# A fused attention and expert block on 8 cores: first scores ahead of the second keys, a halved spread load, shared sums moved off VectorE, and new orders

## The chip, the cores and the metric

One Trainium2 chip, all 8 cores, each with one eighth of the batch and with copies of all weights. The metric is device microseconds of the slowest core. TensorE is called PE here, VectorE DVE, ScalarE ACT, GpSimd POOL, and SyncE, which issues all DMAs, SP.

## The reference, cut to what matters

```python
def reference(x, ctx, g_xattn, g_ffn, w_router, w_gate, w_up, w_down, w_sh_gate, w_sh_up, w_sh_down, w_sh_expert_gate):
    # x, ctx: 64 sequences of 64 tokens, width 256; 16 heads of 16; fp32
    h = x + tanh(g_xattn) * causal_attention(layernorm(x), ctx, ctx)
    t = layernorm(h)
    probs = softmax(t @ w_router)                      # 16 experts
    combine = top 4 of probs, divided by their sum, 0 elsewhere
    moe = sum_e ((silu(t @ w_gate[e]) * (t @ w_up[e])) * combine[:, e]) @ w_down[e]      # 128 wide
    shared = (silu(t @ w_sh_gate) * (t @ w_sh_up)) @ w_sh_down                           # 704 wide
    return h + tanh(g_ffn) * (moe + sigmoid(t @ w_sh_expert_gate) * shared)
```

## The kernel before, in words

A core has 512 tokens: 4 **pairs** of sequences (128 tokens each), and 2 **groups** of two pairs (256 tokens). Attention goes by pairs 0 to 3, the expert part by groups. The order of the work on each engine is written out by hand in `ORDER` (lines 57 to 108): a list of `step:number` for PE, SP, Pool, ACT and DVE, which the loops at the end of each engine's block walk through. An engine does its list strictly in order; semaphores hold each step until its inputs are there. So a step that waits holds up everything behind it in its own list.

**Attention of pair p.** `flatten:p` (L622, ACT) lays out the context, PE turns it (`keys:p`, L1003), ACT (L633) and for pair 0 also DVE (L801) write it to `k_block`. Pairs 2 and 3 load their keys ready-made. DVE normalizes (`norm1`, L777 on; `center1`), PE turns the queries (`queries`, L1012), ACT copies them (`query_copy`, L641), PE makes `score` (L1034). Then, for each half of the heads: DVE masks and takes the maximum (`mask0`, `mask1`; L814, L818), POOL subtracts it (`shift0`, `shift1`; L560), ACT takes `exp` (L662), PE turns the result (`turn`, L1049), ACT copies it (`turned`, L669), PE multiplies with the values (`value`, L1062), DVE scales (`scale`, L828, L831). DVE adds the residual and starts the second norm (`residual`, L843 on), POOL takes the root (`root2`, L552), DVE makes a shift (`center2`, L852), ACT applies it (L656), PE turns it (`project`, L1072), ACT copies it twice (`hidden_in`, L678, L679), and DVE (pairs 0, 1; L859) or POOL (pairs 2, 3; L591) makes the low part `x2t_lo`. `route:p` (L1083) makes the logits; DVE picks the top 4 (`choose`, L871 to L879), ACT takes `exp` (`route_exp`, L685), DVE combines (`combine`, L888 to L901), ACT divides (`divide`, L693), PE turns the result (`weigh`, L1089) and ACT copies it (`weigh`, L699). `route:1` also waits for that last copy of pair 0 (L1080).

**Expert part.** There are 22 chunks of 128 hidden columns: 6 shared (the last one 64 wide) and 16 experts. Everything is fp32 split in a high and a low part, so that each product is three matmuls (`three`, L993 to L997). The 32 steps n are: shared chunks and experts 0 to 3 for group 0 (n = 0 to 9), experts 4 to 15 for both groups at once (n = 10 to 21, the wide steps), experts 0 to 3 for group 1 (22 to 25), and the shared chunks for group 1 (26 to 31). A step n is `gate_up:n` on PE (12 matmuls), `tanh:n` (ACT, L723), `gated:n` (DVE, L913 and L917), for experts a multiplication with the routing weights (`weigh:n`, POOL, L572), `hi:n` (ACT, L734), `lo:n` (DVE, L413), and `down:n` on PE, which adds to sums in PSUM. `weights:c` loads chunk c (SP, L451), rounds it (ACT, L710), and makes its low parts: `wgu_lo` (L403; on POOL for chunks 0, 3, 6 and 9, else on DVE) and `wd_lo` (L580, POOL). `gate_up:0` needs `x2t_lo` of pairs 0 and 1. `gate_up:3` writes the bank of step 0 and so needs `lo:0`.

**Routing weights.** `combine:g` stores the routing weights of a group to DRAM (L461), `spread:k` loads those of four experts and one group back, repeated over the 128 partitions (L474, 512 KB). `SPREAD_LOADS` gives their order; number 2 is that of experts 4 to 7 for group 1, the last thing that the first wide step (`weigh:10` on POOL) needs.

**Sums.** `sums:0` (`add_sums`, L925 to L939, DVE) adds gate times the shared sum of group 0 to `resid`, and frees its bank for `down:6`; `sums:1` to `sums:3` do the rest, and `y` stores the result (L480). `warm` (L1152) issues matmuls without use to keep PE busy at the places in `WARM`.

## Time and profile before

| | us |
|---|---|
| median of 3 runs (lowest, highest) | 139.09 (138.56, 139.44) |
| the profiled execution, device time | 139.74 |
| its span, first to last instruction of the slowest core (core 0) | 138.0 |
| the other cores' spans | 134.0 to 137.7 |

The device time of the profiled execution is 1.74 us more than its span. A line of a timeline reads: start in us, length in us, engine, line, operation, output<-inputs, shape, count, and in brackets the idle time of the engine before it and what ended it.

### The profile page before, as it was taken

How to read it: one execution, taken by the hardware profiler on the slowest of the kernel's cores; microseconds unless marked ns; L12 is line 12 of the kernel's file. 1: busy time of each engine (PE TensorE's matmuls, PEld its weight loads, DVE VectorE, ACT ScalarE, POOL GpSimd, SP SyncE). 2: the span in 40 equal slices, each digit the busy share in tenths (PEclk: the TensorE clock that was granted, in tenths of full speed). 3: DMA queues.
4: the chain of work that ended last, by engine and by line, in shares of the span. 5: the costliest groups of instructions: out<-in, count | busy, mean ns of one | idle time of the engine just before them, and what ended most of it. 6: DMA issues, size and time to landing. Idle time of an engine off the chain costs nothing.

```text
span 138.0 us, 2677 instructions; the slowest of 8 cores (134.0 to 138.0 us)
## 1 busy us (share of the span) xinstructions
PE 126.0 (91%) x942; PEld 106.9 (77%) x944; DVE 101.6 (74%) x255; ACT 68.5 (50%) x149; POOL 65.5 (47%) x81
## 2 busy tenths in 40 slices
PE   6958998989959999999998699999999999999991
PEld 2433665789748979978885598898898999999991
DVE  2527888997999999966651867999948275496962
ACT  4464797748764886753111663176324242343030
POOL 4613673979922957240007937954430947240000
PEclk9985699999999999999999999999999999999999
DMA  4897599950289968403589230900040000000202
GB/s 114 188 320 188 132 286 292 197 147 7 15 223 171 306 248 233 123 27 66 62 139 343 83 119 3 296 6 0 5 152 0 0 0 2 5 0 0 78 0 76
DMA packets 10717, 16.05 MB, mean 116 GB/s; under 512 B 1136, under 2 KB 7504, under 8 KB 10704
## 3 DMA queue, kind: packets, MB, share of 16 engines
q1 hardware_dynamic: 10704, 15.88, 43.7%
q8 instruction: 7, 0.11, 0.3%
q14 instruction: 6, 0.05, 0.1%
HBM read 15.32 MB, written 0.56 MB: 115 GB/s over the span
## 4 chain that ended last, share of the span: by engine, by line
PE 55%; DVE 19%; issue 12%; POOL 5%; DMA 4%; ACT 2%; SPq 1%; DVEq 0%; POOLq 0%; ACTq 0%
PE ffn_ps L995 10%; PE ffn_ps L996 9%; PE ffn_ps L997 9%; PE att_ps L995 7%; PE att_ps L997 7%; PE att_ps L996 7%; DMA v_raw<-in_values 4%; DVE wgu_lo L403 3%; POOL act L572 3%; PE att_ps L1034 2%; DVE act L913 2%; DVE stats L777 1%; DVE act L917 1%; PE att_ps L1049 1%; DVE scores L814 1%
## 5 line engine op out<-in xcount | busy, mean ns | idle before, releaser
L572 POOL TENSOR_TENSOR act<-act,spread 128x512 f32<-128x512 f32 (+1 forms) x20 | 23.6, 1189 | 32.8 <-DVE act L917 19.7
L995 PE MATMUL ffn_ps<-x2t_hi,w_hi 128*128 128x256 f32 (+1 forms) x86 | 27.7, 322 | 0.4 <-DVE x2t_lo L859 0.4
L996 PE MATMUL ffn_ps<-x2t_lo,w_hi 128*128 128x256 f32 (+1 forms) x86 | 26.9, 313 | 0.0
L997 PE MATMUL ffn_ps<-x2t_hi,wgu_lo 128*128 128x256 f32 (+1 forms) x86 | 26.9, 313 | 0.0
L413 DVE TENSOR_TENSOR h_lo<-act,h_hi 128x512 fp32r<-128x512 f32 (+2 forms) x22 | 17.3, 798 | 11.9 <-ACT h_hi L734 11.9
L734 ACT ACTIVATE h_hi<-act 128x512 fp32r<-128x512 f32 (+2 forms) x22 | 11.1, 520 | 22.8 <-POOL act L572 19.4
L580 POOL TENSOR_TENSOR wd_lo<-raw,w_hi 128x256 fp32r<-128x256 f32 (+1 forms) x22 | 17.8, 830 | 4.4 <-ACT w_hi L710 4.4
L710 ACT ACTIVATE w_hi<-raw 128x768 fp32r<-128x768 f32 x21 | 17.3, 844 | 1.9 <-PE att_ps L997 1.8
L995 PE MATMUL ffn_ps<-w_hi,h_hi 128*128 128x256 f32 (+1 forms) x50 | 15.0, 300 | 3.4 <-DVE h_lo L413 2.9
L995 PEld LDWEIGHTS ffn_ps<-x2t_hi,w_hi 128*128 128x128 f32 x86 | 16.2, 188 | 2.1 <-issue 0.9
L997 PEld LDWEIGHTS ffn_ps<-x2t_hi,wgu_lo 128*128 128x128 f32 x86 | 16.2, 188 | 1.0
L996 PEld LDWEIGHTS ffn_ps<-x2t_lo,w_hi 128*128 128x128 f32 x86 | 16.2, 188 | 1.0
L723 ACT ACTIVATE act<-ffn_ps 128x256 f32<-128x256 f32 (+2 forms) x24 | 10.7, 452 | 12.1 <-PE ffn_ps L997 8.0
L403 DVE TENSOR_TENSOR wgu_lo<-raw,w_hi 128x512 fp32r<-128x512 f32 (+1 forms) x18 | 15.7, 884 | 1.2 <-ACT w_hi L710 1.1
L913 DVE SCALAR_TENSOR_TENSOR act<-act,ffn_ps 128x256 f32<-128x256 f32 (+2 forms) x24 | 12.1, 505 | 4.7 <-ACT act L723 4.7
L996 PE MATMUL ffn_ps<-wd_lo,h_hi 128*128 128x256 f32 (+1 forms) x50 | 14.1, 282 | 0.0
L997 PE MATMUL ffn_ps<-w_hi,h_lo 128*128 128x256 f32 (+1 forms) x50 | 14.0, 280 | 0.0
L995 PE MATMUL att_ps<-x2t_hi,w_hi 128*128 128x512 f32 (+1 forms) x38 | 13.4, 353 | 0.0
L996 PE MATMUL att_ps<-x2t_lo,w_hi 128*128 128x512 f32 (+1 forms) x38 | 13.4, 353 | 0.0
L997 PE MATMUL att_ps<-x2t_hi,wgu_lo 128*128 128x512 f32 (+1 forms) x38 | 13.4, 352 | 0.0
L995 PEld LDWEIGHTS ffn_ps<-w_hi,h_hi 128*128 128x128 f32 (+1 forms) x50 | 9.4, 187 | 4.8 <-issue 3.5
L560 POOL TENSOR_TENSOR probs<-scores,row_max 128x512 f32<-128x512 f32 x8 | 8.7, 1084 | 7.7 <-DVE row_max L818 7.6
(135 smaller groups left out, 267.8 us busy)
## 6 DMA issues: line engine op xcount, KB each, us to landing
raw<-in_weights SPq DMA_DIRECT2D x21, 384.0 KB, 7.3
spread<-combine_rows SPq DMA_DIRECT2D x8, 512.0 KB, 7.4
v_raw<-in_values SPq DMA_DIRECT2D x4, 264.0 KB, 5.9
k_block<-in_keys SPq DMA_DIRECT2D x8, 128.0 KB, 5.4
resid<-in_x SPq DMA_DIRECT2D x4, 128.0 KB, 5.2
out<-resid SPq DMA_DIRECT2D x4, 128.0 KB, 1.8
raw<-in_last_gate_up SPq DMA_DIRECT2D x1, 128.0 KB, 5.3
raw<-in_last_down SPq DMA_DIRECT2D x1, 64.0 KB, 5.7
```

Source lines behind the costliest of these rows:

```text
L403: return engine.tensor_tensor(wgu_lo[:, at, 0:width], raw[:, i % STAGING, 0:width], wgu_hi[:, at, 0:width].bitcast(f32), ALU.subtract)
L413: return engine.tensor_tensor(hidden(h_lo, n, where), product(n, where), hidden(h_hi, n, where).bitcast(f32), ALU.subtract)
L560: nc.gpsimd.tensor_tensor(probs[:, part, :], scores[:, part, :], row_max[:, part].unsqueeze(2).broadcast_to([128, HEADS // 2, SEQ]), ALU.s ...
L572: nc.gpsimd.tensor_tensor(values, values, weight, ALU.mult).then_inc(weighted, 1)
L580: nc.gpsimd.tensor_tensor(wd_lo[0:n, at, :], raw[0:n, slot, CHUNK_WIDTH:], wd_hi[0:n, at, :].bitcast(f32), ALU.subtract).then_inc(wd_lo_ma ...
L710: nc.scalar.activation(w_hi[:, at, :], raw[:, slot, :], ACT.Copy).then_inc(w_hi_made, 1)
L723: nc.scalar.activation(hidden(act, n), gate_and_up(n)[0], ACT.Tanh, scale=0.5)\
L734: nc.scalar.activation(hidden(h_hi, n, where), product(n, where), ACT.Copy)\
L913: nc.vector.scalar_tensor_tensor(out=hidden(act, n, where), in0=hidden(act, n, where), scalar=1.0, in1=gate[:, where], op0=ALU.add, op1=AL ...
L995: nc.tensor.matmul(out_ap, a_hi, b_hi, start=first, stop=False, skip_group_check=True)
L996: nc.tensor.matmul(out_ap, a_hi, b_lo, start=False, stop=False, skip_group_check=True)
L997: return nc.tensor.matmul(out_ap, a_lo, b_hi, start=False, stop=last, skip_group_check=True)
```

## The change

1. On PE, `score:0` is done ahead of `keys:1`, and ACT copies the queries ahead of flattening and writing the second keys. Four warming matmuls follow `keys:1`.
2. Spread load 2 is issued as two halves (two experts each), the first on a semaphore of its own, and SP waits until both have landed before it issues anything else. `weigh:10` and `weigh:11` need the first half alone.
3. `sums:0` is done by ACT (scaled copies from PSUM to a new buffer `shared_part`) and one POOL addition, instead of two DVE instructions. `down:6` waits for ACT's copies.
4. All five lists of `ORDER` are new.

```diff
+HALVED = 2
...
 ORDER = {
     "PE":
-        "keys:0 queries:0 keys:1 score:0 queries:1 score:1 turn0:0 turn1:0 value0:0 value1:0 turn0:1 turn1:1 "
-        "value0:1 value1:1 project:0 queries:2 score:2 route:0 project:1 gate_up:0 weigh:0 gate_up:1 route:1 "
-        "gate_up:2 gate_up:3 weigh:1 turn0:2 turn1:2 value0:2 queries:3 value1:2 down:0 down:1 score:3 "
-        "gate_up:4 project:2 gate_up:5 gate_up:6 route:2 down:2 down:3 down:4 weigh:2 turn0:3 turn1:3 "
-        "value0:3 value1:3 gate_up:7 down:5 gate_up:8 gate_up:9 project:3 down:6 down:7 route:3 gate_up:10 "
-        "weigh:3 down:8 gate_up:11 down:9 gate_up:12 gate_up:13 gate_up:14 down:10 down:11 down:12 gate_up:15 "
+        "keys:0 queries:0 score:0 queries:1 keys:1 score:1 turn0:0 turn1:0 value0:0 value1:0 turn0:1 turn1:1 "
+        "value0:1 value1:1 queries:2 project:0 score:2 route:0 project:1 gate_up:0 weigh:0 route:1 gate_up:1 "
+        "gate_up:2 weigh:1 turn0:2 turn1:2 value0:2 value1:2 queries:3 gate_up:3 down:0 score:3 down:1 "
+        "project:2 gate_up:4 route:2 down:2 gate_up:5 gate_up:6 weigh:2 turn0:3 down:3 turn1:3 value0:3 "
+        "value1:3 gate_up:7 gate_up:8 gate_up:9 project:3 down:4 down:5 route:3 gate_up:10 down:6 down:7 "
+        "weigh:3 down:8 down:9 gate_up:11 gate_up:12 gate_up:13 gate_up:14 down:10 down:11 down:12 gate_up:15 "
...
     "SP":
-        "load_keys:2 weights:4 weights:5 load_values:2 weights:6 weights:7 load_values:3 load_keys:3 "
-        "weights:8 weights:9 combine:0 weights:10 weights:11 spread:0 weights:12 weights:13 weights:14 "
-        "weights:15 weights:16 weights:17 weights:18 spread:1 combine:1 weights:19 spread:2 spread:3 spread:4 "
-        "weights:20 weights:21 spread:5 spread:6 spread:7 y:0 y:1",
+        "load_keys:2 load_values:2 load_values:3 weights:4 weights:5 load_keys:3 weights:6 weights:7 "
+        "weights:8 combine:0 weights:9 weights:10 spread:0 spread:1 weights:11 weights:12 weights:13 "
+        "weights:14 weights:15 weights:16 weights:17 weights:18 combine:1 spread:2 spread:3 spread:4 spread:5 "
+        "weights:19 spread:6 weights:20 weights:21 spread:7 y:0 y:1",
     "Pool":
-        "pack:0 root1:1 shift0:0 shift1:0 shift0:1 shift1:1 pack:1 root1:2 root2:0 root1:3 root2:1 weights:0 "
-        "weights:1 weights:2 shift0:2 shift1:2 weights:3 weights:4 pack:2 weights:5 pack:3 weights:6 "
+        "pack:0 root1:1 shift0:0 shift1:0 shift0:1 pack:1 shift1:1 root1:2 root2:0 root1:3 root2:1 weights:0 "
+        "weights:1 pack:2 shift1:2 shift0:2 weights:2 weights:3 pack:3 weights:4 weights:5 root2:2 weights:6 "
...
     "ACT":
-        "flatten:0 keys:0 flatten:1 gates:0 query_copy:0 keys:1 weights:0 query_copy:1 exp0:0 weights:1 "
-        "exp1:0 turned0:0 turned1:0 exp0:1 weights:2 exp1:1 turned0:1 turned1:1 weights:3 center2:0 center1:2 "
-        "hidden_in:0 query_copy:2 weights:4 center2:1 weights:5 hidden_in:1 route_exp:0 divide:0 center1:3 "
-        "tanh:0 weigh:0 hi:0 exp0:2 route_exp:1 tanh:1 weights:6 divide:1 tanh:2 exp1:2 weigh:1 tanh:3 "
+        "flatten:0 keys:0 query_copy:0 flatten:1 query_copy:1 keys:1 exp0:0 gates:0 weights:0 exp1:0 "
+        "turned0:0 turned1:0 exp0:1 exp1:1 turned0:1 turned1:1 center1:2 weights:1 center2:0 query_copy:2 "
+        "hidden_in:0 center2:1 weights:2 hidden_in:1 route_exp:0 weights:3 weights:4 divide:0 center1:3 "
+        "weigh:0 weights:5 exp1:2 route_exp:1 exp0:2 tanh:0 tanh:1 divide:1 tanh:2 weigh:1 turned0:2 "
...
     "DVE":
-        "norm1:0 center1:0 norm1:1 keys:0 center1:1 mask0:0 mask1:0 mask0:1 mask1:1 weights:1 gates:0 "
-        "scale0:0 scale1:0 norm1:2 residual:0 norm1:3 center1:2 center2:0 scale1:1 scale0:1 residual:1 "
-        "hidden_in:0 weights:2 center2:1 mask0:2 choose:0 hidden_in:1 combine:0 center1:3 mask1:2 gated:0 "
-        "choose:1 lo:0 combine:1 gated:1 gated:2 weights:4 gated:3 scale0:2 lo:1 scale1:2 lo:2 residual:2 "
+        "norm1:0 center1:0 norm1:1 keys:0 center1:1 mask0:0 mask1:0 mask0:1 mask1:1 norm1:2 norm1:3 scale0:0 "
+        "scale1:0 center1:2 residual:0 scale0:1 scale1:1 center2:0 residual:1 weights:1 center1:3 hidden_in:0 "
+        "gates:0 center2:1 mask1:2 choose:0 hidden_in:1 combine:0 mask0:2 weights:2 choose:1 weights:4 "
+        "combine:1 gated:0 gated:1 gated:2 scale0:2 lo:0 scale1:2 lo:1 residual:2 lo:2 weights:5 center2:2 "
...
-WARM = {"start": 9, "keys": (0, 0), "queries": (2, 0), "score": (0, 1), "turn1": (0, 1), "value1": (0, 5),
+WARM = {"start": 9, "keys": (0, 4), "queries": (2, 0), "score": (0, 1), "turn1": (0, 1), "value1": (0, 5),
...
+    count = sum(q % 2 == quad % 2 for q, g in SPREAD_LOADS[:last + 1])
+    return count - (last == HALVED and i < QUAD // 2)
...
+                width = QUAD // 2 if k == HALVED else QUAD
+                for i in range(0, QUAD, width):
+                    rows = combine_dram[quad * QUAD + i:quad * QUAD + i + width, g, :]
+                    sp.dma_start(spread[:, slot, g, i:i + width, :],
+                                 rows.unsqueeze(0).broadcast_to([128, width, GROUP]))\
+                        .then_inc(half_spread if k == HALVED and i == 0 else spread_loaded[slot], 16)
+                if k == HALVED:
+                    sp.wait_ge(half_spread, 16)
+                    sp.wait_ge(spread_loaded[slot], 16 * spreads_loaded(quad, (g,), QUAD - 1))
...
+            def add_shared():
+
+                pool.wait_ge(sums_scaled, GROUP_PAIRS)
+                nc.gpsimd.tensor_tensor(resid[:, 0:GROUP_PAIRS, :], resid[:, 0:GROUP_PAIRS, :], shared_part[:, :, :],
+                                        ALU.add).then_inc(shared_added, GROUP_PAIRS)
...
+            def scale_shared():
+
+                for p in range(GROUP_PAIRS):
+                    sc.wait_ge(down_done, done(SHARED_CHUNKS - 1, p))
+                    sc.wait_ge(gate_made, p + 1)
+                    nc.scalar.activation(shared_part[:, p, :], sums_ps[0][p], ACT.Copy,
+                                         scale=shared_gate[:, p:p + 1]).then_inc(sums_scaled, 1)
...
                 if n == SHARED_CHUNKS:
-                    te.wait_ge(sums_added, GROUP_PAIRS)
+                    te.wait_ge(sums_scaled, GROUP_PAIRS)
```

In the rest of the lists: ACT does its `sums:0` after `weights:11`, POOL its `sums:0` between `weigh:17` and `weights:17`; PE's second half moves some `down` steps past `gate_up` steps (the ones next to each other keep their order); and DVE does `sums:2` right ahead of `sums:3`, behind the last `lo:31`, where it stood ahead of `lo:29`.

## Rows read from the trace of the kernel before

**Rows 1.** The page, busy time of the engines over the span, and in 40 slices.
```profile
PE 126.0 (91%) x942; PEld 106.9 (77%) x944; DVE 101.6 (74%) x255; ACT 68.5 (50%) x149; POOL 65.5 (47%) x81
...
PE   6958998989959999999998699999999999999991
```
**Rows 2.** Timeline of core 0, PE: the first gate_up and the three later stalls.
```profile
28.16 0.36 PE L995 MATMUL ffn_ps<-x2t_hi,w_hi 128*128 128x256 f32 x1 [0.37 <-DVE x2t_lo L859]
...
40.11 0.36 PE L995 MATMUL ffn_ps<-w_hi,h_hi 128*128 128x256 f32 x1 [1.44 <-DVE h_lo L413]
...
76.68 0.36 PE L995 MATMUL ffn_ps<-w_hi,h_hi 128*128 128x256 f32 x1 [1.45 <-DVE h_lo L413]
...
78.87 0.39 PE L995 MATMUL ffn_ps<-w_hi,h_hi 128*128 128x256 f32 x1 [0.53 <-POOL wd_lo L580]
```
**Rows 3.** Core 2 (DVE's keys, first gate_up, last sum) and core 5 (last sum).
```profile
7.30 0.88 DVE L801 TENSOR_SCALAR k_block<-att_ps,key_side 128x256 f32<-128x256 f32 x2 [0.52 <-PE att_ps L1003]
...
27.85 0.36 PE L995 MATMUL ffn_ps<-x2t_hi,w_hi 128*128 128x256 f32 x1 [0.37 <-DVE x2t_lo L859]
...
135.03 0.48 DVE L936 SCALAR_TENSOR_TENSOR resid<-att_ps,shared_gate,resid 128x256 f32<-128x256 f32 x1
...
134.10 0.47 DVE L936 SCALAR_TENSOR_TENSOR resid<-att_ps,shared_gate,resid 128x256 f32<-128x256 f32 x1
```
**Rows 4.** Core 5, PE by stretches: length, busy (count), granted clock, DMA share, GB/s.
```profile
38.00:42.00 4.00, 3.82 (x25) 0.57 0.77 202
```
**Rows 5.** Timeline of core 0 from the first keys to the first gate_up.
```profile
6.60 0.87 DVE L801 TENSOR_SCALAR k_block<-att_ps,key_side 128x256 f32<-128x256 f32 x2
8.43 0.66 PE L1003 MATMUL ffn_ps<-ident,v_flat 128*128 128x128 f32 x4 [1.75 <-ACT v_flat L622]
8.96 1.57 ACT L633 ACTIVATE k_block<-ffn_ps,key_side 128x256 f32<-128x256 f32 x4 [0.23 <-PE ffn_ps L1003]
9.01 1.89 PE L1034 MATMUL att_ps<-k_block,q_t 64*64 64x256 f32 x16
10.99 0.72 DVE L814 COPY_PREDICATED scores<-causal,att_ps 128x512 f32<-128x512 uint8 x1 [3.21 <-PE att_ps L1034]
16.23 0.69 DVE L818 TENSOR_REDUCE row_max<-scores 128x8 f32<-128x512 f32 x1
24.24 1.11 PE L1034 MATMUL att_ps<-k_block,q_t 64*64 64x256 f32 x16 [0.47 <-ACT q_t L641]
```
**Rows 6.** Timeline of core 0, DVE: weights:4; and POOL in the same stretch.
```profile
35.26 3.15 DVE L403 TENSOR_TENSOR wgu_lo<-raw,w_hi 128x512 fp32r<-128x512 f32 x1
35.34 0.61 POOL L545 COPY v_block<-v_raw 128x512 f32<-128x512 f32 x1
35.91 1.26 POOL L403 TENSOR_TENSOR wgu_lo<-raw,w_hi 128x512 fp32r<-128x512 f32 x1
37.14 0.72 POOL L580 TENSOR_TENSOR wd_lo<-raw,w_hi 128x256 fp32r<-128x256 f32 x1
```
**Rows 7.** Core 0, DVE later; core 7's weights:4; and ACT's weight roundings in the costliest groups.
```profile
87.52 1.77 DVE L413 TENSOR_TENSOR h_lo<-act,h_hi 128x512 fp32r<-128x512 f32 x1
...
34.34 0.69 DVE L403 TENSOR_TENSOR wgu_lo<-raw,w_hi 128x512 fp32r<-128x512 f32 x1
...
L710 ACT ACTIVATE w_hi<-raw 128x768 fp32r<-128x768 f32 x21 | 17.3, 844 | 1.9 <-PE att_ps L997 1.8
```
**Rows 8.** Core 0: the spread load and its user; all spread loads' time to landing.
```profile
66.39 1.47 SPq L474 DMA_DIRECT2D spread<-combine_rows  x3
...
73.47 1.29 POOL L572 TENSOR_TENSOR act<-act,spread 128x512 f32<-128x512 f32 x1 [13.09 <-DMA spread<-combine_rows]
...
DMA to landing us min/median/max: 4.0/7.4/9.0
```
**Rows 9.** Core 0, DVE: the shared sums of group 0, and the last sums.
```profile
54.75 0.86 DVE L936 SCALAR_TENSOR_TENSOR resid<-ffn_ps,shared_gate,resid 128x256 f32<-128x256 f32 x2
...
134.91 0.48 DVE L936 SCALAR_TENSOR_TENSOR resid<-ffn_ps,shared_gate,resid 128x256 f32<-128x256 f32 x1 [1.23 <-PE ffn_ps L997]
```

More of the change, by code:

```diff
@@ L178, in quad_of, with spreads_loaded @@
     return (STEPS[n][0] - SHARED_CHUNKS) // QUAD
-def spreads_loaded(quad, groups):
+def spreads_loaded(quad, groups, i):
     last = max(SPREAD_LOADS.index((quad, g)) for g in groups)
-    return sum(q % 2 == quad % 2 for q, g in SPREAD_LOADS[:last + 1])
+    count = sum(q % 2 == quad % 2 for q, g in SPREAD_LOADS[:last + 1])
+    return count - (last == HALVED and i < QUAD // 2)
 def lo_count(i):
@@ L371, in flamingo_block @@
                              "hi_ready", "lo_ready", "lo_pool", "down_done"))
-        half_made2, gate_made, sums_added = (sem(n) for n in ("half_made2", "gate_made", "sums_added"))
+        half_made2, gate_made, sums_scaled, shared_added, sums_added = (sem(n) for n in (
+            "half_made2", "gate_made", "sums_scaled", "shared_added", "sums_added"))
         def after(eng, semaphore, count):
@@ L472, in load_spread @@
                                                             if not is_shared(n) and quad_of(n) == used)))
-                rows = combine_dram[quad * QUAD:(quad + 1) * QUAD, g, :]
-                sp.dma_start(spread[:, slot, g, :, :], rows.unsqueeze(0).broadcast_to([128, QUAD, GROUP]))\
-                    .then_inc(spread_loaded[slot], 16)
+                width = QUAD // 2 if k == HALVED else QUAD
[7 more added lines that the diff above has]
+                    sp.wait_ge(spread_loaded[slot], 16 * spreads_loaded(quad, (g,), QUAD - 1))
             def store_y(g):
                 for p in range(GROUP_PAIRS * g, GROUP_PAIRS * (g + 1)):
-                    sp.wait_ge(sums_added, GROUP_PAIRS + p + 1 if g == 0 else 2 * GROUP_PAIRS + p + 1)
+                    sp.wait_ge(sums_added, p + 1 if g == 0 else GROUP_PAIRS + p + 1)
                     sp.dma_start(out[p * PAIR:(p + 1) * PAIR, :], resid[:, p, :]).then_inc(y_stored, 16)
@@ L567, in weigh @@
                 (c, groups), slot = STEPS[n], quad_of(n) % 2
-                pool.wait_ge(spread_loaded[slot], 16 * spreads_loaded(quad_of(n), groups))
+                i = (c - SHARED_CHUNKS) % QUAD
+                pool.wait_ge(spread_loaded[slot], 16 * spreads_loaded(quad_of(n), groups, i))
+                if n == FIRST:
+                    pool.wait_ge(half_spread, 16)
                 pool.wait_ge(upped, n + 1)
-                weight = spread[:, slot, groups[0]:groups[-1] + 1, (c - SHARED_CHUNKS) % QUAD, :]
+                weight = spread[:, slot, groups[0]:groups[-1] + 1, i, :]
                 values = hidden(act, n).rearrange("p (g t) -> p g t", g=len(groups))
@@ L614, in _ @@
                     hidden_lo(n)
+                if step == "sums":
+                    add_shared()
         @block.scalar
@@ L770, in _ @@
                     hidden_hi(n)
+                if step == "sums":
+                    scale_shared()
         @block.vector
@@ L933, in add_sums @@
                         ve.wait_ge(gate_made, pair + 1)
-                    if k in (1, 3):
-                        ve.wait_ge(sums_added, GROUP_PAIRS * k)
+                    if k == 1:
+                        ve.wait_ge(shared_added, GROUP_PAIRS)
+                    if k == 3:
+                        ve.wait_ge(sums_added, 2 * GROUP_PAIRS)
                     nc.vector.scalar_tensor_tensor(
@@ L986, in _ @@
                     hidden_lo(n)
-                if step == "sums":
+                if step == "sums" and n > 0:
                     add_sums(n)
```

6 lines of the change are left out of this document (4 added, 2 removed), and 47 rows, old and new, of the table ORDER.

## The prediction

> **What bounds the kernel now.** I read the page's shares and slices first. The reader is to see PE busy 91% of the span, with nearly all slices from the ninth on at 9, and DVE second at 74% [rows 1]. So the time is a start, then a long stretch that PE's matmuls fill, then a short end. PE's waits show where it is not full: after the first `gate_up` at 28.16 us only three stalls of some size stand, 1.44 us at 40.11, 1.45 us at 76.68 and 0.53 us at 78.87 [rows 2]. From 78.87 to the end of the matmuls there is none. The metric is the slowest core, so the cores' timelines come next. Core 0 adds its last sum at 135.31 (the two of the tail are 0.40 apart) [rows 9], core 2 at 135.03, core 5 at 134.10 [rows 3]. Core 5's granted clock is 0.57 from 38 to 42 us, so the lower level, 1.2 GHz, for most of that time, right behind its own form of the first stall [rows 4]; that costs 4 x 0.43 = 1.7 us. A gain must therefore come at the start, at the two stalls, or from that clock. Engines off the path give nothing.
>
> **Start (parts 1 and 4).** Before, `keys:1` stands ahead of `score:0` and waits for the second context: PE idles 1.75 us, `score:0` starts at 9.01, and DVE's first mask at 10.99 [rows 5]. In the new order `score:0` needs only the first keys. DVE writes them until 7.47 (6.60 + 0.87), ACT copies the queries meanwhile. So S, the new start of `score:0`, is 7.6 on core 0. On core 2 DVE's keys end at 8.18 [rows 3], S = 8.3, the latest of the cores.
> The pair-1 chain then sets the pace. `score:0` takes 1.11 us at the full clock [rows 5] (1.89 at the lower one, as at 9.01), `queries:1` and `keys:1` about 1.0, ACT writes the second keys in 1.57: `score:1` starts at S + 1.1 + 1.0 + 1.6 + 0.1 = S + 3.8. The mask starts some 1.23 after a score starts at full clock, and a pair's two masks take half of 16.92 - 10.99 = 5.93, at most 3.0, and 2.73 where DVE never waits (0.72 + 0.04 + 0.69, less the overlap, per half). The last maximum ends at S + 3.8 + 1.23 + 2.73 = S + 7.8. It ended at 16.92 on core 0. From there to `gate_up:0` DVE is nearly full: 28.16 - 16.92 = 11.2 before. The new list drops `weights:2` (0.6 to 0.7) from that stretch and adds a shift of 0.1, so 10.65. `gate_up:0` comes at S + 18.45: core 0 at 26.05 (2.1 earlier), core 2 at 26.75 (1.1 earlier than 27.85). On a core that had no late data the two orders tie, since `keys:1` now waits for `score:0`; there (core 5) I take 0.2. Bounds for the slowest core: 0 (the tie) to 2.1. I take core 2's 1.1.
> SP moves `load_keys:2` forward with `score:0`, and `weights:4` behind two value loads. ACT needs chunk 4 only after `hidden_in:1`, some 8 us after its issue, so that is hidden; uncovered it would cost about 1.
>
> **Middle, the stall at 40 us.** It comes from DVE. `weights:4` takes 3.15 us there instead of 0.69, and its last 0.6 us begin only when POOL's unbroken run of a copy and two subtractions ends at 37.86 [rows 6]. On core 7 DVE came first and took 0.69 [rows 7]. The new order puts `gate_up:3` behind the values, so that PE has 1.4 us more to do before `down:0`, and `score:3` before `down:1`. That covers the 1.44. But new waits come in. Counting from `gate_up:0` = T: ACT now rounds chunks 3 and 4 (2 x 0.84, [rows 7]) ahead of `divide:0`, so `weigh:0` on PE waits until T + 1.9 instead of T + 1.5. `route:1` follows at once, ahead of `gate_up:1`, and waits for ACT's division (0.3), centre (0.6) and copy (0.27), my estimate from rows of the same steps: T + 2.7. PE idles 1.2 us that `gate_up:1` covered before. `route:2` waits about 0.6, because POOL does `weights:6` and `weights:7` (2.7 us) ahead of `hidden_in:2`; small waits add 0.3. Old 1.44 and 0.4 of small ones go, 2.1 come: net +0.3. Bounds: -1.4 to +1.8.
>
> The SBUF page of the Trainium skill ("SBUF — State Buffer", Who interferes with whom) says that a VectorE instruction with two SBUF inputs and a GpSimd instruction that reads SBUF exclude each other, and that the one that starts first blocks the other for its whole length. By that rule `weights:4` would have waited for one POOL instruction, at most 1.3 us; the row shows that it waited through three. This speaks against the new order, and is the first rival below.
>
> **The spread load (part 2).** On core 0 the load is issued at 66.39 with two others behind it; POOL's first wide step starts at 73.47, 7.1 us later [rows 8]. PE wants `down:10` at 75.23 and gets it at 76.68, and 0.53 more is lost at 78.87 [rows 2]. A wide step needs 3.2 us from POOL's start to `down:10`, so the load must land about 1.5 us earlier. The fastest spread load took 4.0 us [rows 8]. Half of one, with nothing behind it, should take 3 to 4, and is no longer preceded by `weights:19`: 3 us earlier, twice what is needed. The order of PE up to `down:10` has the same work before it, so both stalls go: -2.0 where they were (cores 0 and 2), -1.3 on core 5, 0 on the cores that had none. Queued behind SP's new wait are spread loads 3 to 5 and `weights:19`; their users come over 10 us later. Bounds: -2.0 to 0.
>
> **Shared sums (part 3).** DVE loses 0.86 us [rows 9]; ACT gains two copies of 0.4, POOL one 128x512 addition of 1.3 to 1.7. PE's `down:6` now waits for ACT, but `route:3` and `gate_up:10` (3 us) stand between. POOL's part stands ahead of `weights:17`, with some 2 us to spare before `down:17`. DVE is not the bound there: 0 (bounds -0.4 to +0.5).
>
> **Tail.** `sums:2` (0.88) moves into DVE's idle 1.23 us ahead of the last sums [rows 9]: 0. PE's second half has the same matmuls, and no wait that I can find: 0 to +1.
>
> **Sum.** Core 2: 135.03 - 1.1 + 0.3 - 2.0 = 132.2. Core 5, if its clock falls again: 134.10 - 0.2 + 0.3 - 1.3 = 132.9. The slowest core is then core 5, 2.4 us before the old 135.31. The profiled execution took 139.74, 0.65 above the median of the runs shown, 139.09. So 137.3 by the profiled one, and 136.7 by the median.
>
> **Rivals.**
> *DVE is locked out (0.18).* `weights:4` now stands right behind `choose:1`, at T + 4.2, ahead of `combine:1`, all the `gated` steps and `lo:0`. POOL at that time runs `weights:2`, `weights:3`, `pack:3`, `weights:4`, `weights:5` without a wait between: 0.72 + 2.0 + 0.6 + 0.72 + 0.72, until about T + 8.3. If DVE is held to the end of the run, as at 35.26 [rows 6], everything behind it comes 4.1 us later, `weigh:1` on PE with it. That gives 136.7 + 4.1 = 140.8, slower than before; it decides from 2.4 us of such waiting. For it: all cores but core 7 have a row of some 3.1 us there. Against: at 87.52 DVE waited for one POOL instruction alone and took 1.77 [rows 7], and so by the page's rule the cost would be 0 to 1.3.
> *The load was not the cause, or half of it is no faster (0.15).* Then the 2.0 stays on core 2: 135.03 - 1.1 + 0.3 = 134.2, or 138.0. For it: no row says how much of the 7.1 us is latency, which half the size leaves as it is. Against: the 4.0 us of the fastest full one.
> *More goes (0.15).* Without the 40 us stall core 5 keeps its clock (131.2), and if `route:1` finds its input early, core 2 has 131.0: 4.3 less, 134.8.
>
> **How the numbers follow.** The forecast, 136.7, has 0.52; its own spread is about 1 us either way. A measurement tells about 1% from no change: faster is under 137.7, slower over 140.5. Faster: most of 0.52, the 0.15, and a third of the second rival, 0.66. Slower: the lock-out with 3.8 us or more, or with a clock that falls behind it, 0.14. Within 1%: 0.20. The range goes from 134.4 to 140.4.
>
> **What would show it.** Right: `score:0` at about 7.6 to 8.3 and the first `gate_up` at or before 26.8 on every core; `route:1` waiting about 1.2 us; no stall at `down:1`; POOL's first 128x512 step no later than 43 us after the first `gate_up`, and no stall at `down:10`. Wrong: a DVE L403 row over 2 us near T + 4 with PE idle behind it, a first `gate_up` at 27 or later on a core with S at 8.3, or PE stalls behind 80 us, which I take to be none.

## The result, and the profile after

| | before | after |
|---|---|---|
| median of 4 runs each (lowest, highest), us | 139.11 (138.56, 139.44) | 137.72 (137.16, 137.88) |
| the profiled execution, us | 139.74 | 137.88 |
| its slowest core's span (core 0 both times), us | 138.0 | 136.1 |

The ratio is 0.9883, 95% interval 0.9846 to 0.9919: 1.2% faster, by the text's bound of 1% just past "no change" (the two medians alone are 1.0% apart). The forecast of 136.7 was 1.0 us too low. All ratios here and below leave out executions over 1.5% above the fastest of the same kernel, and those in which one half of the cores was slowed. In each of the four runs of the kernel after, the slowest core was the one with the lowest granted clock (0.975 or 0.987).

The kernel after has new line numbers: L1029 to L1031 are the three matmuls (L995 to L997 before), L1068 is `score`, L1117 `route`, L408 DVE's and POOL's `wgu_lo` (L403), L418 `lo` (L413), L594 `wd_lo` (L580), L586 POOL's `weigh` (L572), L970 the last sums (L936), L481 the spread loads (L474).

Timelines of PE in the kernel after. The first five rows are core 0, the last three core 2; they answer to [rows 2, 5].

```profile
8.54 2.00 PE L1068 MATMUL att_ps<-k_block,q_t 64*64 64x256 f32 x16
27.65 0.35 PE L1029 MATMUL ffn_ps<-x2t_hi,w_hi 128*128 128x256 f32 x1 [0.59 <-DVE x2t_lo L891]
28.43 0.41 PE L1030 MATMUL ffn_ps<-x2t_lo,w_hi 128*128 128x256 f32 x1
28.64 0.41 PE L1031 MATMUL ffn_ps<-x2t_hi,wgu_lo 128*128 128x256 f32 x1
31.00 0.74 PE L1117 MATMUL att_ps<-w_route,x2t 128*128 128x17 f32 x4 [0.45 <-ACT combine_t L721]
...
7.70 1.11 PE L1068 MATMUL att_ps<-k_block,q_t 64*64 64x256 f32 x16 [0.41 <-ACT q_t L663]
25.76 0.36 PE L1029 MATMUL ffn_ps<-x2t_hi,w_hi 128*128 128x256 f32 x1 [0.57 <-DVE x2t_lo L891]
76.54 0.36 PE L1029 MATMUL ffn_ps<-w_hi,h_hi 128*128 128x256 f32 x1 [1.30 <-DVE h_lo L418]
```

The reader is to see four things. `score:0` starts earlier (9.01 before on core 0), but on core 0 it takes 2.00 us and on core 2 1.11. The 1.44 us stall of [rows 2] at 40.11 is gone and a wait of 0.45 at `route:1` has come. On core 0 the first `gate_up`'s matmuls start 0.21 us apart (28.43, 28.64); on core 2 they start 0.12 apart (26.08, 26.20). And core 2 has a stall of 1.30 us at `down:12`, where before the stalls stood at `down:10` and behind it.

Core 0 by stretches: length, busy time (count) of PE, PEld, DVE, ACT, POOL, granted clock, DMA share, GB/s.

```profile
28.00:30.00 2.00, 2.00 (x12) 2.00 (x11) 1.93 (x5) 1.41 (x3) 0.76 (x2) 0.50 0.83 330
```

0.50 is the lower level, 1.2 GHz. Ahead of it PE had waited 0.59 us.

The last sums, DVE of core 0 and of core 5, answer to [rows 3, 9]:

```profile
133.44 0.47 DVE L970 SCALAR_TENSOR_TENSOR resid<-att_ps,shared_gate,resid 128x256 f32<-128x256 f32 x1
...
129.93 0.47 DVE L970 SCALAR_TENSOR_TENSOR resid<-att_ps,shared_gate,resid 128x256 f32<-128x256 f32 x1
```

I use two numbers for each core from here on: G, the start of the first `gate_up`, and D, the distance from there to the start of the last sum. Core 0 has D = 133.44 - 27.65 = 105.79.

| core | 0 | 1 | 2 | 3 | 4 | 5 | 6 | 7 |
|---|---|---|---|---|---|---|---|---|
| G before | 28.16 | 26.49 | 27.85 | 27.09 | 26.15 | 26.23 | 26.14 | 27.25 |
| G after | 27.65 | 26.00 | 25.76 | 26.00 | 26.28 | 25.96 | 27.21 | 25.72 |
| D before | 107.15 | 106.12 | 107.18 | 104.66 | 105.69 | 107.87 | 108.34 | 104.04 |
| D after | 105.79 | 104.00 | 106.17 | 106.05 | 105.09 | 103.97 | 104.53 | 104.10 |

The mean G falls by 0.60 (26.92 to 26.32). D has a floor that several cores share, since they run the same list with the same durations: 104.0 after. Before, core 3, which had the 40 us stall and no other, shows 104.66. (Core 7 has 104.04 without it, with 0.52 lost at `down:12`: its DVE came ahead of POOL, [rows 7].) What a core has above its floor is a late load or a fallen clock.

The load, in the timelines of SP and POOL of core 7 and then core 2 (the first SP row of four loads starts with the first half), answers to [rows 8]:

```profile
62.92 4.77 SPq L481 DMA_DIRECT2D spread<-combine_rows  x4
66.17 2.55 POOL L586 TENSOR_TENSOR act<-act,spread 128x512 f32<-128x512 f32 x2 [9.55 <-DMA spread<-combine_rows]
...
63.35 7.76 SPq L481 DMA_DIRECT2D spread<-combine_rows  x4
68.38 2.55 POOL L586 TENSOR_TENSOR act<-act,spread 128x512 f32<-128x512 f32 x2 [11.67 <-DMA spread<-combine_rows]
70.89 2.33 POOL L594 TENSOR_TENSOR wd_lo<-raw,w_hi 128x256 fp32r<-128x256 f32 x2
73.19 1.28 POOL L586 TENSOR_TENSOR act<-act,spread 128x512 f32<-128x512 f32 x1
```

From the issue to POOL's first wide step it is 3.25 us on core 7 and 5.03 on core 2; over the cores 3.3 to 5.0, where before it was 4.5 to 8.3. On core 2 POOL then does 2.33 us of `wd_lo` ahead of the third wide step, and `down:12` stalls.

### The profile page after: what moved, and what is told of

The parts are those of the page before. It is cut to its first block, busy times and chain, and to the rows that moved or that the text cites. A ratio compares the mean times of both kernels' runs of the same rounds, so it can differ in the third digit from the quotient of the medians.

```text
span 136.1 us, 2689 instructions; the slowest of 8 cores (132.5 to 136.1 us)
## 1 busy us (share of the span) xinstructions
PE 126.0 (93%) x946; PEld 107.6 (79%) x948; DVE 99.3 (73%) x253; ACT 68.8 (50%) x151; POOL 67.7 (50%) x82
## 4 chain that ended last, share of the span: by engine, by line
PE 65%; DVE 12%; DMA 8%; POOL 4%; issue 4%; ACT 4%; DVEq 0%; SPq 0%; ACTq 0%; POOLq 0%
PE ffn_ps L1029 12%; PE ffn_ps L1031 11%; PE ffn_ps L1030 11%; PE att_ps L1029 7%; PE att_ps L1031 7%; PE att_ps L1030 7%; DMA v_raw<-in_values 3%; PE att_ps L1068 3%; DVE scores L846 3%; POOL act L586 3%; DMA combine_rows<-combine_t 3%; DMA spread<-combine_rows 2%; PE att_ps L1096 1%; POOL wd_lo L594 1%; ACT k_block L655 1%
## 5 line engine op out<-in xcount | busy, mean ns | idle before, releaser
L586 POOL TENSOR_TENSOR act<-act,spread 128x512 f32<-128x512 f32 (+1 forms) x20 | 23.6, 1184 | 27.8 <-DVE act L949 17.7
L1029 PE MATMUL ffn_ps<-x2t_hi,w_hi 128*128 128x256 f32 (+1 forms) x86 | 27.9, 324 | 0.8 <-DVE x2t_lo L891 0.6
L1031 PE MATMUL ffn_ps<-x2t_hi,wgu_lo 128*128 128x256 f32 (+1 forms) x86 | 27.4, 319 | 0.0
L1030 PE MATMUL ffn_ps<-x2t_lo,w_hi 128*128 128x256 f32 (+1 forms) x86 | 27.4, 318 | 0.0
L418 DVE TENSOR_TENSOR h_lo<-act,h_hi 128x512 fp32r<-128x512 f32 (+2 forms) x22 | 16.9, 781 | 9.6 <-ACT h_hi L764 9.5
L594 POOL TENSOR_TENSOR wd_lo<-raw,w_hi 128x256 fp32r<-128x256 f32 (+1 forms) x22 | 18.5, 859 | 0.0
L1029 PEld LDWEIGHTS ffn_ps<-x2t_hi,w_hi 128*128 128x128 f32 x86 | 16.6, 193 | 2.3 <-issue 1.3
L1031 PEld LDWEIGHTS ffn_ps<-x2t_hi,wgu_lo 128*128 128x128 f32 x86 | 16.7, 194 | 1.0
L1029 PE MATMUL ffn_ps<-w_hi,h_hi 128*128 128x256 f32 (+1 forms) x50 | 14.8, 297 | 0.0
L408 DVE TENSOR_TENSOR wgu_lo<-raw,w_hi 128x512 fp32r<-128x512 f32 (+1 forms) x18 | 14.0, 807 | 0.7 <-ACT w_hi L732 0.7
L1031 PE MATMUL ffn_ps<-w_hi,h_lo 128*128 128x256 f32 (+1 forms) x50 | 14.1, 281 | 0.0
L1029 PE MATMUL att_ps<-x2t_hi,w_hi 128*128 128x512 f32 (+1 forms) x38 | 13.5, 356 | 0.2 <-DVE wgu_lo L408 0.2
L1031 PE MATMUL att_ps<-x2t_hi,wgu_lo 128*128 128x512 f32 (+1 forms) x38 | 13.4, 352 | 0.0
L563 POOL TENSOR_TENSOR rstd<-rstd,minus_half 128x1 f32<-128x1 f32 x8 | 4.7, 597 | 15.0 <-DVE rstd L813 15.0
```

Source lines behind the costliest of these rows:

```text
L408: return engine.tensor_tensor(wgu_lo[:, at, 0:width], raw[:, i % STAGING, 0:width], wgu_hi[:, at, 0:width].bitcast(f32), ALU.subtract)
L418: return engine.tensor_tensor(hidden(h_lo, n, where), product(n, where), hidden(h_hi, n, where).bitcast(f32), ALU.subtract)
L586: nc.gpsimd.tensor_tensor(values, values, weight, ALU.mult).then_inc(weighted, 1)
L594: nc.gpsimd.tensor_tensor(wd_lo[0:n, at, :], raw[0:n, slot, CHUNK_WIDTH:], wd_hi[0:n, at, :].bitcast(f32), ALU.subtract).then_inc(wd_lo_ma ...
L1029: nc.tensor.matmul(out_ap, a_hi, b_hi, start=first, stop=False, skip_group_check=True)
L1030: nc.tensor.matmul(out_ap, a_hi, b_lo, start=False, stop=False, skip_group_check=True)
```

## The experiments

All ratios are to the kernel before on the same chip. The theory before the first runs: start, stall at 40 us and spread load each give their part, and nothing gives it back.

### One part at a time, on the kernel before

**Start alone.**

```diff
-PE  keys:0 queries:0 keys:1 score:0 queries:1 score:1
+PE  keys:0 queries:0 score:0 queries:1 keys:1 score:1
-ACT flatten:0 keys:0 flatten:1 gates:0 query_copy:0 keys:1 weights:0 query_copy:1 exp0:0 weights:1
+ACT flatten:0 keys:0 query_copy:0 flatten:1 query_copy:1 keys:1 exp0:0 gates:0 weights:0 weights:1
-WARM "keys": (0, 0)
+WARM "keys": (0, 4)
```

> The kernel before, with only part 1 of the change: PE does keys:0, queries:0, score:0, queries:1, keys:1, score:1; ACT copies the queries ahead of the second keys; four warming matmuls follow keys:1; all the rest of the orders as before. Theory (the start brings about 1.1 us by itself, and nothing gives it back): score:0 at 7.6 to 8.3 on cores at the full clock, the first gate_up 0.6 to 1.5 us earlier on the average of the cores, the stalls behind 38 us as before, 1.4 each, and the time 138.0 to 138.5. Rival (the start is worth nothing alone, since DVE is nearly full from the last maximum to the first gate_up and the orders of DVE were rewritten too): score:0 earlier, the first gate_up within 0.3 us of before, time 139.1.

Measured: ratio 0.9991 (0.9954 to 1.0028). `score:0` came at 7.5 to 8.8 instead of 8.3 to 9.4, and the mean G was 26.90 against 26.92. The rival holds. The timeline of DVE on core 3 shows where it went:

```profile
11.21 0.69 DVE L818 TENSOR_REDUCE row_max<-scores 128x8 f32<-128x512 f32 x1
12.56 0.74 DVE L814 COPY_PREDICATED scores<-causal,ffn_ps 128x512 f32<-128x512 uint8 x1 [0.66 <-PE ffn_ps L1034]
```

Before, DVE goes from pair 0's last maximum to pair 1's first mask with no pause. Now it idles 0.66 us there, for `score:1`, which had to wait for the later second keys. At the full clock G stood 17.85 us behind `score:0` before (cores 3 to 6: 17.84 to 17.86), and stands 18.55 behind it here. `score:0` is 0.8 us earlier on the mean, and 0.7 of it is given back at once; half-rate scores on three cores (1.89 to 1.98 us) take the rest. Cores 5 and 6 show something else: there DVE's `weights:4` took 0.68, no stall stands at 40 us, and D is 103.14 and 103.09.

**Spread load alone.** The code of part 2 and

```diff
-SP  combine:1 weights:19 spread:2
+SP  combine:1 spread:2 weights:19
```

> The kernel before, with only part 2: spread load 2 in two halves, SP waiting for both, and spread:2 ahead of weights:19. Theory (the wide steps began late because of this load): the first 128x512 step on POOL no more than 43 us after the first gate_up, no stall at down:10, 1.3 to 2.0 us less on the cores that had both stalls, time 137.3 to 137.9. Rival (the load's fixed part is most of it, or POOL's order behind it stalls down:12 just as well): a stall of over 1 us stays at 75 to 79 us on most cores, and the time is within 0.5 us of 139.1.

Measured: ratio 0.9862 (0.9807 to 0.9917), 137.59 us. No core has a stall at `down:10` to `down:12`, and six of the eight have D between 104.65 and 104.67. This one part gives as much as the whole change. (It holds three edits: the halving, SP's wait and the place ahead of `weights:19`.)

**DVE's step alone.**

```diff
-DVE choose:1 lo:0 combine:1 gated:1 gated:2 weights:4 gated:3
+DVE choose:1 weights:4 lo:0 combine:1 gated:1 gated:2 gated:3
```

> The kernel before, with one DVE step moved: weights:4 stands right behind choose:1, as in the kernel after. Theory (the 1.44 us stall at 40 us is the 3.15 us of this one DVE instruction, and where it meets POOL decides how long it waits): the instruction takes 0.7 to 1.3 us at the new place, the stall at down:1 is 0.3 or less, and the time is 1.0 to 1.5 us less, 137.6 to 138.1. Rival (DVE is starved wherever POOL works without a pause, and the stall went in the kernel after only because PE had more to do ahead of down:0 and down:1): the row stays at 2.5 us or more, PE idles behind it, and the time is 139.1 or more.

Measured: ratio 0.9982 (0.9936 to 1.0027). DVE's step took 0.75 to 0.77 us on every core, and the stall at `down:1` went; PE waits 0.54 to 0.57 at `gate_up:3` instead. Core 0, without a late load, has D = 131.23 - 27.46 = 103.77, 0.9 below 104.66. But the time did not follow. The PE timeline of core 1 has the longest of the stalls at `down:10`:

```profile
74.92 0.36 PE L995 MATMUL ffn_ps<-w_hi,h_hi 128*128 128x256 f32 x1 [1.94 <-DVE h_lo L413]
```

Five of the cores have a stall of 0.4 to 1.94 there, where the largest before was 1.51. My reading is that a core that comes to `down:10` earlier waits longer for the same load. This profile alone does not show it, since the run with only part 1 has a stall of up to 2.13 there and the next run one of 1.76, both without this gain; the run with load and DVE's step together, below, speaks for it.

**The copy in POOL's run.**

```diff
-Pool weights:4 pack:2 weights:5 pack:3 weights:6
+Pool weights:4 pack:2 pack:3 weights:5 weights:6
```

> The kernel before, with one POOL step moved: pack:3 stands ahead of weights:5 instead of behind it, so POOL's run around DVE's weights:4 has the same instructions in another order, and no copy stands next to be started while DVE waits. Theory (the copy, a POOL instruction with one input, is what DVE doesn't get past): the DVE instruction takes 0.7 to 1.4 us, and the stall at 40 us goes. Rival (the kind of the POOL instruction doesn't matter, only that the next one is queued): 2.5 us or more, stall of 1.4 as before.

Measured: a single execution, 138.54 us. DVE's row stays at 3.14 to 3.16 on all eight cores. Core 0, DVE and then POOL:

```profile
34.04 3.14 DVE L403 TENSOR_TENSOR wgu_lo<-raw,w_hi 128x512 fp32r<-128x512 f32 x1
...
34.00 0.72 POOL L580 TENSOR_TENSOR wd_lo<-raw,w_hi 64x256 fp32r<-64x256 f32 x1
34.68 1.26 POOL L403 TENSOR_TENSOR wgu_lo<-raw,w_hi 128x512 fp32r<-128x512 f32 x1
35.91 0.72 POOL L580 TENSOR_TENSOR wd_lo<-raw,w_hi 128x256 fp32r<-128x256 f32 x1
```

DVE ends 0.55 us behind the third subtraction, with no copy between. The copy is not the cause; what is stays open.

### Undoing one part of the kernel after

**Whole load.** `HALVED` off, the waits on `half_spread` gone, the new orders kept.

> The kernel after, with part 2 undone: spread load 2 is one load again, nothing waits on SP behind it, and the first wide step waits for it; orders as in the kernel after. Theory (the two part experiments leave part 2 as what carries the gain): POOL's first 128x512 step comes 1.5 to 3 us later on most cores, the last sum 1 to 2 us later on those, and the time is 138.7 to 139.6. Rival (the new orders, with the load issued ahead of weights:19, would carry it without the halving): first wide step within 1 us of the kernel after, time 137.5 to 138.2.

Measured: ratio 1.0054 (1.0011 to 1.0098), slower than the kernel before. The PE timeline of core 5:

```profile
75.44 0.39 PE L1027 MATMUL ffn_ps<-w_hi,h_hi 128*128 128x256 f32 x1 [2.10 <-POOL wd_lo L592]
...
79.84 0.36 PE L1027 MATMUL ffn_ps<-w_hi,h_hi 128*128 128x256 f32 x1 [1.29 <-DVE h_lo L418]
```

Four cores took 5.8 to 7.6 us from the issue to POOL's first wide step, the others 4.0 to 4.4, and those four lose 0.8 to 2.6 at `down:10` and then 1.3 at `down:12`. The new orders need the early load more than the old ones: the mean G is 26.16 here against 26.92, and POOL does `weights:10` and `weights:11` only behind `weigh:11`. The first row names POOL's `wd_lo` as what ended the wait: `down:10` itself now waits for `weights:10` behind two wide steps, 3.7 us behind POOL's start (75.44 - 71.74) where it was 3.2 before. Both the halving and SP's wait are gone here; the next one takes away the wait alone.

**Halved, but not alone.**

```diff
-                if k == HALVED:
-                    sp.wait_ge(half_spread, 16)
-                    sp.wait_ge(spread_loaded[slot], 16 * spreads_loaded(quad, (g,), QUAD - 1))
```

> The kernel after, with SP's wait behind the two halves taken away, so that spread loads 3 to 5 and weights:19 are queued right behind them. Theory (the halved load is early because nothing shares the 16 DMA engines with it): from issue to POOL's first wide step 4.5 to 7 us instead of 3.3 to 5.0, stalls of over 1 us at 74 to 79 us on most cores, time 138.5 to 139.5. Rival (the halving and the semaphore of its own are enough, as the first half is ahead in the queues): 3.3 to 5.0 us as in the kernel after, time 137.5 to 138.0.

Measured: ratio 0.9981 (0.9938 to 1.0023). From the issue to POOL's first wide step: 5.76, 3.37, 4.43, 6.15, 3.57, 5.87, 5.86, 3.48 us. Four of the cores came late again; SP and POOL of core 3:

```profile
64.55 1.95 SPq L481 DMA_DIRECT2D spread<-combine_rows  x4
...
70.70 2.56 POOL L583 TENSOR_TENSOR act<-act,spread 128x512 f32<-128x512 f32 x2 [12.55 <-DMA spread<-combine_rows]
```

So the wait on SP carries most of the gain. The halving without it is at most a small gain: this ratio and that of the run with the whole load have overlapping intervals. A whole load with the wait was not run, so what the halving adds to the wait is open.

Why the wait helps is not what I expected. All cores had the same loads queued behind the first half, and cores 1, 4 and 7 still took 3.37 to 3.57, as in the kernel after. A queue that is full behind it does not by itself make a load late. Core 7 and then core 3 in the 2 us that begin 1.5 us behind the issue, with the DMA share and the GB/s at the end of each row:

```profile
64.99:66.99 2.00, 2.00 (x10) 1.65 (x9) 1.05 (x2) 0.16 (x1) 0.02 (x1) 1.00 0.96 262
66.05:68.05 2.00, 2.00 (x11) 1.61 (x10) 1.23 (x2) 0.00 (x0) 0.00 (x0) 1.00 0.32 67
```

Core 7's DMA engines were 96% busy and moved 262 GB/s, core 3's only 32% and 67. The late cores also come in a pattern. Take the cores as neighbours, 0 and 1, 2 and 3, 4 and 5, 6 and 7: over the executions that count of this run and of the run before it, 64 of 68 such pairs have exactly one core with a span over 135.6 us. Other ways to pair the cores (0 with 2, 0 with 3, 0 with 4, and so on) give 26, 42 and 32. In the kernel after, the two latest loads (5.03 and 4.90) are those of cores 2 and 3. So which core is late depends on its neighbour, and SP's wait, which every core does, holds back the neighbour's loads as well as its own. That the neighbour's loads are the cause is argued, not shown: it would take a run with the wait on one core of each pair alone.

The Trainium skill ("DMA: Bandwidth & Descriptors", Queues, rings and completion order) says that each DMA engine takes a queue's descriptors in the order of the ring. Cores 1, 4 and 7 agree with that; the four late cores do not show whose loads held them up.

**Shared sums back on DVE.**

```diff
-DVE gated:9 lo:6 choose:3          ACT weights:11 sums:0 weights:12      Pool weigh:17 sums:0 weights:17
+DVE gated:9 lo:6 sums:0 choose:3   ACT weights:11 weights:12             Pool weigh:17 weights:17
```

> The kernel after, with part 3 undone: the shared sums of pairs 0 and 1 are two DVE instructions again, behind lo:6 on DVE, and ACT's copies and POOL's addition are gone; down:6 waits for DVE. Theory (DVE isn't the bound there, so that moving 0.86 us off it is worth nothing): the distance from the first gate_up to the last sum stays at 104.0 on the cores with no clock fall and an early load, and the time is within 0.4 us of the kernel after, 137.3 to 138.1. Rival (DVE was late there and h_lo is what down:6 to down:9 wait for): new PE waits of over 0.3 us between 60 and 75 us, time 0.5 or more longer, 138.2 or more.

Measured: ratio 0.9866 (0.9777 to 0.9954), 137.81 us. Core 3 has D = 129.85 - 25.85 = 104.00, the floor of the kernel after to the hundredth, and no PE wait over 0.1 us stands between 50 and 75 us. No gain of part 3 is to be seen, in the trace or in the time.

**`route:1` back.**

```diff
-PE  weigh:0 route:1 gate_up:1
+PE  weigh:0 gate_up:1 route:1
```

> The kernel after, with one PE step moved back: route:1 stands behind gate_up:1. Theory (PE's waits for the first routing weights, 0.45 us at route:1 and what weigh:0 waits, are pure loss in the new order, since gate_up:1 could cover them): no PE wait of over 0.3 us between the first gate_up and 32 us, the distance from first gate_up to last sum 103.4 to 103.6 instead of 104.0, time 137.0 to 137.4. Rival (the routing chain behind route:1 is then 1 us later, and down:0, the values of pair 2 or the first wide step wait for it in turn): the distance stays at 104.0 or more, and the wait comes back between 33 and 48 us or at 75 us.

Measured: ratio 0.9948 (0.9905 to 0.9992), and 0.65% more than the kernel after by the two ratios. The rival holds, and with a larger price than the text had. PE and DVE of core 2:

```profile
32.65 0.28 PE L1123 MATMUL att_ps<-ident,combine 128*16 128x128 f32 x1 [1.93 <-ACT combine L715]
...
30.03 1.65 DVE L408 TENSOR_TENSOR wgu_lo<-raw,w_hi 128x512 fp32r<-128x512 f32 x1
```

`choose:1` comes later, DVE's `weights:4` meets another POOL step and takes 1.65 us, and `weigh:1` on PE waits 1.93 for the division: D is 105.2 to 105.6 on the cores with no other loss. On cores 0, 3, 4 and 6 the clock is at its lower level for part of the stretch right behind that wait (0.50 to 0.62 from 34 to 36 us), and D is 106.1 to 107.3. The 0.45 us at `route:1` is the smaller price.

### Towards a better one

**`wd_lo` early.**

```diff
-Pool weigh:9 weigh:10 weigh:11 weights:10 weights:11 weigh:12
+Pool weigh:9 weights:10 weights:11 weigh:10 weigh:11 weigh:12
```

> The kernel after, with POOL's weights:10 and weights:11 ahead of weigh:10 instead of behind weigh:11. POOL idles 11.7 us there on core 2, waiting for the spread load. Theory (the 1.30 us stall at down:12 on the cores whose half load landed after 5 us is POOL's 2.33 us of these two steps ahead of weigh:12): that stall goes or falls below 0.3 on every core, the distance from first gate_up to last sum is 104.0 to 104.3 on all cores with no clock fall, and the time 137.2 to 137.6, since the slowest core is one with a clock fall in some runs. Rival (down:12 waits for the second half of the load or for the hidden values): the stall stays at 1 us or more on cores with a landing of 5 us.

Measured: ratio 0.9811 (0.9723 to 0.9900), 137.07 us. No core has a stall at 74 to 79 us. The half loads took 3.2 to 4.4 us here; at 4.44 core 6 has none, where core 4 of the kernel after had 0.51 at 4.14. A load of 5.0 us did not come up here. POOL of core 1, where three wide steps now run in a row:

```profile
68.53 4.25 POOL L586 TENSOR_TENSOR act<-act,spread 128x512 f32<-128x512 f32 x3 [8.49 <-DMA spread<-combine_rows]
```

Cores 0, 1, 6 and 7 have D = 103.98 to 104.02. So POOL's order made the stall of core 4. For the loads of cores 2 and 3 the next run, which keeps this order, has the nearest case: 4.83 us on its core 5, no stall, and D = 103.98. The intervals of this ratio and of that of the kernel after overlap, so that the better time is likely and not shown.

**And 12 warming matmuls.** `"start": 9` becomes `12`, in the kernel above.

> The kernel after with weights:10 and weights:11 early on POOL (the run before this one of that kind) and, in addition, 12 warming matmuls at the start of PE instead of 9. Theory (cores that idle 0.65 to 2.1 us ahead of the first keys run these and often score:0 at half rate, 1.97 us instead of 1.11, and are the slowest): no PE idle of over 0.5 us ahead of the first keys on most cores, score:0 takes 1.11 us on at least seven cores, the first gate_up stands 18.1 us behind score:0 there, and the time is 136.3 to 136.8 against 137.1. Rival (the fall of the clock is not set by that idle time, or three more matmuls delay the keys as much as they save): as many cores with a half-rate score:0 as before, and a time of 137.0 to 137.6.

Measured: ratio 0.9675 (0.9568 to 0.9781), 136.73 us. The ratio rests on the two shortest of four executions, 135.21 and 135.86. The others took 137.59 and 137.75, each with one core at a mean clock of 0.975. The medians of all executions, 136.73 against 140.34, give 0.974. In the kernel above five of the eight cores took 1.59 to 2.00 us for `score:0`; here all eight take 1.11. First the kernel above on core 1, then this one on core 2, PE:

```profile
6.46 0.63 PE L1037 MATMUL att_ps<-ident,v_flat 128*128 128x128 f32 x4 [1.33 <-ACT v_flat L644]
8.15 1.97 PE L1068 MATMUL att_ps<-k_block,q_t 64*64 64x256 f32 x16 [0.41 <-ACT q_t L663]
```

```profile
6.36 0.71 PE L1037 MATMUL att_ps<-ident,v_flat 128*128 128x128 f32 x4
8.13 1.11 PE L1068 MATMUL att_ps<-k_block,q_t 64*64 64x256 f32 x16 [0.41 <-ACT q_t L663]
```

G stands 18.06 to 18.08 behind `score:0` on seven of the eight cores. That the three matmuls do it is likely and rests on one profile: over the profiles of the kernel after and its five other variants, 15 of 48 cores took 1.59 us or more. Later falls remain (three cores with a mean clock of 0.975 to 0.987). Against the kernel above the intervals overlap. This version has the lowest ratio of those that were run, but its interval is made without the two longer executions, and the kernel after was measured at another time, against a kernel before of 139.11 instead of 140.34. By how much it is better is open.

**Load and DVE's step together, on the kernel before.** Both diffs from above.

> The kernel before with part 2 (halved spread load, alone, ahead of weights:19) and DVE's weights:4 behind choose:1, both of them. Theory (with the load out of the way, the 40 us stall is worth its size, which the run with the DVE step alone could not show since a core that comes earlier waits longer for the load): the distance from the first gate_up to the last sum 103.7 to 103.9 instead of 104.66 with part 2 alone, and the time 136.7 to 137.1, 0.5 to 0.9 less than part 2 alone. Rival (what the stall gives is taken back by clock falls or a later wait): distance 104.4 or more on cores at the full clock, time 137.4 or more.

Measured: ratio 0.9846 (0.9750 to 0.9941). Cores 4, 5 and 6 have D = 103.78 or 103.79, where the load alone had 104.66: in the timeline the stall is worth 0.87 us. In the ratio it isn't resolved (load alone 0.9862), since the interval is 1.9% wide and the slowest core of the profile is one with a mean clock of 0.963. The mean span of all cores over the executions that count is steadier. Against the kernel before on the same chip it is 0.17 us lower with DVE's step alone, 0.66 lower with the load alone, and 1.66 lower with both. So the step gives about 1 us once the load is early, and next to nothing ahead of a late one, as far as runs on two chips can be set side by side.

**And the start.** Part 1, and DVE's `weights:2` behind `hidden_in:1`.

> The kernel of the run above, and part 1 (score:0 first) with DVE's weights:2 moved out of the stretch between the last maximum and the first gate_up, behind hidden_in:1. No shared sums on ACT and POOL, and the old orders else. Theory (part 1 alone gave nothing because it lengthens the stretch from score:0 to the first gate_up from 17.85 to 18.55 us; it pays once 0.65 us of DVE work leaves that stretch): the first gate_up 17.9 to 18.0 us behind score:0 on cores at the full clock, the distance from there to the last sum as in the run above, time 136.1 to 136.6. Rival (the start is set by the arrival of the data and not by this order): the first gate_up no earlier on the average of the cores than 26.6 us, time as the run above.

Measured: ratio 0.9791 (0.9722 to 0.9861), 137.15 us. The theory missed twice, and the rival's mark, a mean G of 26.6 or later, came true (26.66). G stays 18.55 us behind `score:0`: the 0.68 us that left DVE became idle time for POOL's root and for `score:2`. And D is 104.54 to 104.59 on the cores with no other loss: DVE's `weights:4` takes 1.43 to 1.45 there, and `gate_up:3` waits 1.23 for `lo:0` instead of 0.55. DVE on core 3:

```profile
23.65 0.21 DVE L864 TENSOR_SCALAR shift<-moments,rstd 128x1 f32<-128x1 f32 x1 [0.33 <-POOL rstd L561]
24.10 0.75 DVE L826 COPY_PREDICATED scores<-causal,att_ps 128x512 f32<-128x512 uint8 x1 [0.24 <-PE att_ps L1046]
```

That stretch is a chain through POOL, ACT and PE, and a busy DVE was not its bound. The kernel after gets its 18.05 in another way, as far as the rows show: it does `residual:1` ahead of `weights:1`, 12.47 us behind `score:0` on core 2, where the start alone has it at 13.34 on its core 3.

## Why the prediction was right, and where not

**The bound and the direction** were right: PE's stream, with gains only at the start, at the two stalls and from the clock; 1.2% faster, inside the range.

**Start.** `score:0` was to come at 7.6 to 8.3, and did on seven cores; core 0, for which 7.6 was said, had 8.54, with its first keys only after 2.09 us of idle PE. The failed step is the one that put every core at the full clock with early data. The sum S + 18.45 itself was 0.4 too long: at the full clock it was 17.85 before and is 18.05 after (core 2: last maximum at S + 7.5, G 10.5 behind it). But cores 0 and 6 ran `score:0` at half rate, 2.00 and 1.97 us, and have 19.11 and 18.92. So the first `gate_up`, which was to come by 26.8 on every core, came at 27.65 and 27.21 there, and the sign of being wrong (27 or later with S at 8.3) came true on core 6. The text saw that the two orders tie on a core with no late data, but not that the old lists lose 0.66 us of DVE on every core by it. The slowest core's start gained 0.5, not 1.1.

**Middle.** The mechanism held: the 1.44 went, `route:1` waits. The size was off: the text had +0.3, the floor of D fell by 0.69. The new waits cost about half of the 2.1 that were summed; the trace shows 0.45 at `route:1` with what `weigh:0` waits, and three of 0.15 to 0.25, where the text had 1.2, 0.6 and 0.3. The new orders do not give all that the long DVE row was worth: where DVE came ahead of POOL in the old ones, D was 103.1, 0.9 below the floor of the kernel after.

**Spread load.** Issue to landing in 3 to 4 us was said, 3.3 to 5.0 is seen, and POOL's first wide step is no later than 42.6 behind G. The stall at `down:10` went on every core. That "both stalls go" failed on cores 2 and 3 (1.30) and 4 (0.5): the text took POOL's order behind the first wide step as it was before, though the change puts `weights:10` and `weights:11` ahead of `weigh:12`. That the spread load is late because of what is queued behind it was taken for granted; the runs leave room for the neighbour core's loads.

**Sums.** 0 was right, by the run with part 3 undone. **Tail**: behind 80 us there is no stall, as said.

**The slowest core.** It was to be core 5 with a falling clock, at 132.9. It was core 0 with a falling clock, at 133.44. Against core 5 of the same profile it pays about 1.1 of half rate ahead of G (19.11 behind `score:0` instead of 18.05) and 1.8 of D. What a fall costs was sized at 1.7 and that is about right. That it moves from core to core, and stood on the slowest one in each of the four runs, should have been a term of every core's sum.

**Profiled run to median.** The text took 0.65 off; the profile after stood only 0.16 above its median. That alone is 0.5 of the 1.0 us, the last sum the other 0.5.

**Rivals.** *DVE is locked out*: it fell. The row near T + 4 is 1.10 to 1.15 on all cores (0.68 alone), and DVE waited for one POOL step. The Trainium skill ("SBUF — State Buffer", Who interferes with whom) would have it so; the kernel before and the run with the copy moved show 3.13 to 3.17, through several steps, so both happen, and no run shows what decides between them. *The load was not the cause*: it fell by the run with part 2 alone and by the two that undo it. *More goes*: half true. Core 5 did keep its clock (1.000) and ended at 129.93, and `route:1` waited 0.45 instead of 1.2, but then core 0's clock fell and core 0 set the time.

**What the runs add.** The parts do not add up. The start alone 0.1%, DVE's step alone 0.2%, the load alone 1.4%, everything without the load's part 0.5% slower. The start alone had no gain to lose, since its mean G did not move. DVE's step alone had one, and it showed in the mean span only with the load early. With the late load, a gain ahead of `down:10` mostly lengthens the wait there.

## What to carry to other kernels

Find the last wait that comes up on some core in every execution, and test a change with that wait in place and with it gone: gains ahead of it may show nothing until it is gone. Where the critical path waits for a transfer, try holding back the transfers behind it on every core; here the ratio was 0.998 without the wait and 0.988 with it. Look at the mean span of all cores beside the slowest one, as it is steadier. Price a moved step on a core at the full clock, and give every core the chance of one fall of the clock when the metric is the slowest of eight.
